# VectorE's order in the first four heads, a split first transfer and eight zero matmuls in an attention and feed-forward kernel on eight cores

**Profiler page.** One profiled execution on the slowest core, in us unless ns is written; L12 is line 12 of the kernel. 1 busy time (PEld: TensorE's weight loads), 2 busy tenths in 40 slices (PEclk: granted clock), 3 DMA queues, 4 the chain that ended last, 5 costly groups with the idle time before them and its releaser, 6 DMA issues.

```text
span 279.5 us, 5461 instructions; the slowest of 8 cores (277.0 to 279.5 us)
## 1 busy us (share of the span) xinstructions
PE 263.7 (94%) x2263; PEld 140.1 (50%) x2263; DVE 221.3 (79%) x388; ACT 150.2 (54%) x203; POOL 92.6 (33%) x59
## 2 busy tenths in 40 slices
PE   3989999899999989979999999999999999999995
PEld 1357455444464436424554455446544654456472
DVE  1458879989979889699979994998777859898734
ACT  1026629466838369665738572957294758530300
POOL 4310005404643329336331733263326330604500
PEclk9999999999999999999999999999999999999999
DMA  7999950667950690890194013801200220000004
GB/s 134 293 342 317 339 183 4 83 202 171 267 193 3 69 339 27 116 286 35 14 247 174 2 14 57 176 2 13 47 1 2 17 42 0 2 2 0 0 2 150
DMA packets 8360, 30.53 MB, mean 109 GB/s; under 512 B 2384, under 2 KB 2960, under 8 KB 6288
## 3 DMA queue, kind: packets, MB, share of 16 engines
q1 hardware_dynamic: 7920, 30.05, 40.9%
q0 software_dynamic: 128, 0.07, 0.3%
q10 hardware_dynamic: 288, 0.07, 0.1%
HBM read 29.11 MB, written 1.08 MB: 108 GB/s over the span
## 4 chain that ended last, share of the span: by engine, by line
PE 71%; DMA 12%; DVE 11%; ACT 2%; issue 1%; SPq 1%; DVEq 0%
PE pP L1122 30%; PE pD L1177 15%; PE pD L1183 7%; PE pP L1110 6%; DMA gall<-group_rows 5%; DMA WQ<-w_pairs 5%; DVE gmax L586 2%; DMA group_rows<-gmax 2%; PE pS L1156 2%; PE pS L1138 1%; PE pA L1055 1%; PE pP L1280 1%; PE pP L1177 1%; PE pD L1055 1%; DVE X L713 1%
## 5 line engine op out<-in xcount | busy, mean ns | idle before, releaser
L1122 PE MATMUL pP<-CHL,WS 128*128 128x512 f16 x480 | 107.1, 379 | 3.0 <-DVE QHL L692 2.1
L1122 PEld LDWEIGHTS pP<-CHL,WS 128*128 128x128 f16 x480 | 45.8, 98 | 57.5 <-ACT WS L409 3.4
L375 POOL TENSOR_TENSOR WS<-WQ,WS 128x1024 f16<-128x1024 f32 x15 | 31.9, 2135 | 67.8 <-ACT WQ L412 67.8
L1177 PE MATMUL pD<-AHL,WS 128*128 128x512 f16 x208 | 49.2, 379 | 2.6 <-DVE X L713 2.6
L375 POOL TENSOR_TENSOR WS<-WD,WS 128x1024 f16<-128x1024 f32 x12 | 26.0, 2164 | 56.0 <-ACT WD L412 56.0
L1177 PEld LDWEIGHTS pD<-AHL,WS 128*128 128x128 f16 x208 | 19.6, 98 | 26.8 <-issue 4.0
L424 ACT ACTIVATE QHL<-pP 128x512 f16<-128x512 f32 x32 | 19.1, 598 | 25.0 <-PE pP L1122 25.0
L1183 PE MATMUL pD<-AHL,WS 128*128 128x512 f16 x104 | 26.7, 379 | 0.0
L692 DVE SCALAR_TENSOR_TENSOR QHL<-pP,QHL 128x512 f16<-128x512 f32 x32 | 22.0, 688 | 5.6 <-ACT QHL L424 4.9
L409 ACT ACTIVATE WS<-WQ,wts 128x1024 f16<-128x1024 f32 x18 | 20.4, 1139 | 5.9 <-DVE wts L660 5.1
L1110 PE MATMUL pP<-WS,CHL 128*128 128x128 f16 x384 | 22.7, 219 | 0.1
(11 more groups left out here) (203 smaller groups left out, 403.1 us busy)
## 6 DMA issues: line engine op xcount, KB each, us to landing
WQ<-w_qkv SPq DMA_DIRECT2D x5, 1536.0 KB, 13.4
WD<-w_dense SPq DMA_DIRECT2D x6, 1024.0 KB, 11.8
tokens_memory<-w_qkv SPq DMA_DIRECT2D x2, 1536.0 KB, 12.7
gall<-group_rows SPq DMA_DIRECT2D x8, 384.0 KB, 6.3
split_memory<-w_dense SPq DMA_DIRECT2D x2, 1024.0 KB, 11.6
WQ<-w_pairs SPq DMA_DIRECT2D x3, 512.0 KB, 10.0
FQ<-q_ffn SPq DMA_DIRECT2D x4, 256.0 KB, 6.8
FB<-w_base SPq DMA_DIRECT2D x4, 256.0 KB, 8.1
```

The costliest lines, as they stand in the source:

```text
L375: pool.tensor_tensor(pair16(i, k, 1), pair32(i, k), pair16(i, k, 0), ALU.subtract).then_inc(low_of_pair(i, k)[0], 1)
L1122: last = mm(pP[t % 2][:, :], WS[i % 2][:, t, w, c, :], CHL[:, h, c, :], start=(c == 0 and w + h == 0), stop=(c == NC - 1 and w == 1))
L1177: mm(pDense(i, c)[:, tokens], WS[i % 2][:, DT + c, w, g, :], attention(i)[:, 0, g, tokens], start=(j == 0 and g == 0 and w == 0), stop=False)
```

**Starting point.**

| what | value |
|---|---|
| time, median of 3 runs | 279.81 us (279.3 to 279.96) |
| time of the profiled execution | 281.28 us |
| its span, slowest core (the others) | 279.5 us (277.0 to 277.9) |
| TensorE busy | 263.7 us, 94% |
| VectorE busy | 221.3 us, 79% |
| ScalarE busy | 150.2 us, 54% |
| GpSimd busy | 92.6 us, 33% |
| chain that ended last | PE 71%, DMA 12%, DVE 11% |

**Computes.**

```python
# x: (128, 32, 512) float32; 8 key/value heads, 4 query heads each, head size 128
c = jnp.einsum('bct,bcd->bdt', x, cond_weights[itok_B_0_15])   # a 32x32 matrix for each sequence
qkv = c @ w_qkv.T
scores = jnp.einsum('bskgd,btkd->bkgst', q, k) / sqrt(128)     # causal, softmax over t
x = x + jnp.einsum('bkgst,btkd->bskgd', softmax(scores), v).reshape(...) @ w_dense.T
y = x @ W.T + 0.5 * (x @ lora_A[itok_B_0_2]) @ lora_B_w.T
x = x + y @ (scale * (qweight - zero_point)).T + bias
```

**Patch.** Three parts. On VectorE and ScalarE the evictions, updates, scale computations and maxima of heads 0 to 3 (and the place of the value eviction on ScalarE for heads 3 to 6) come in another order. The first 256 KB piece of the base matrix comes in two transfers of 128 KB with a semaphore each, and the first fold waits for each half by itself. GpSimd clears a piece of `CHL`, and TensorE runs eight 128x512 matmuls on these zeros, into a bank that is overwritten later, ahead of the first fold.

```diff
-            load_fold(0)
+            sp.dma_start(FQ[:, 0, :].bitcast(i32), q_ffn[0]).then_inc(quant_in[0], 16)
+            for h in range(2):
+                part = slice(h * E // 2, (h + 1) * E // 2)
+                sp.dma_start(FB[:, 0, part], w_first_base[h]).then_inc(base_first[h], 16)
             load_fold(1)
...
+            pool.memset(CHL[:, 0, 0, :], 0.0).then_inc(s["zeros_ready"], 1)
             pool.memset(bd[:, :, :], 0.0).then_inc(s["bd_clear"], 1)
...
+            projected(1, VT)
             exponentials(0)
-            projected(1, VT)
             for i in range(1, KV):
...
-                if i > 1:
+                if i == 2:
                     projected(i, VT)
...
                 probabilities_high(i)
                 if 1 < i < KV - 1:
+                    projected(i + 1, VT)
                     weight_high(i, QKV_PAIRS + 1)
...
-            def scores(i):
+            def scores(i, between=None):
...
                 dve.transpose(pS[:, :], flat(S1[:, :, :])).then_inc(s["s_turned"], 1)
+                if between:
+                    between()
                 dve.wait_ge(s["s_turned"], i + 1)
...
                 scores(0)
+                projected(1, VT)
                 group_max(2, 2)
-                projected(1, VT)
                 projected(1, KT)
...
-                if i > 2:
+                if i > 3:
                     weight_scales(i + 1)
                 if i > 1:
                     attended(i - 1, 0)
                 projected(i, QT)
+                if i == 3:
+                    weight_scales(4)
...
+                if i == 3:
+                    ahead = [None, *ahead]
                 next_max(ahead[0:1] if i > 1 else [])
...
                 elif i == 2:
+                    update(1, 0)
                     weight_scales(3)
                 else:
                     next_max(ahead[3:4])
                 if more:
-                    if i > 1:
+                    if i > 2:
                         update(i - 1, 0)
-                    scores(i)
-                    update(i - 1, 1)
+                        scores(i)
+                        update(i - 1, 1)
+                    else:
+                        scores(i, lambda: update(i - 1, 1))
                     if i == 1:
                         spread_max(1, 2, 0, 3)
-                    next_max(ahead[1:2] if i == 1 else ahead[4:5] if i > 2 else ahead[3:5])
+                    next_max(ahead[1:2] if i == 1 else ahead[4:] if i > 2 else ahead[3:5])
...
             def fold(mc, between=None):
-                pe.wait_ge(base_in[mc], 16)
+                if mc > 0:
+                    pe.wait_ge(base_in[mc], 16)
                 pe.wait_ge(s["ffn_ready"], mc + 1)
                 for ic in range(NC):
+                    if mc == 0 and ic % (NC // 2) == 0:
+                        pe.wait_ge(base_first[ic // (NC // 2)], 16)
...
+            pe.wait_ge(s["zeros_ready"], 1)
+            for n in range(ZEROS):
+                mm(pT[:, :], CHL[:, 0, 0, 0:P], CHL[:, 0, 0, :], start=True, stop=True)
```

More of the change, by code:

```diff
@@ L60, in build_program @@
     w_cond = ext("w_cond", [NCOND, S, S])
-    w_base = ext("w_base", [NC, P, E])
+    w_first_base = ext("w_first_base", [2, P, E // 2])
+    w_base = ext("w_base", [NC - 1, P, E])
     q_ffn = ext("q_ffn", [NC, P, E], i32)
@@ L164, in build_program @@
         names = """wcond_in idx_in la_in lb_in bias_in xt_in out_done
-            rows_ready pool_turn ident16_ready bd_clear bd_ready chain clear_done ones_ready
+            zeros_ready rows_ready pool_turn ident16_ready bd_clear bd_ready chain clear_done ones_ready
             xmax_ready cscale_ready c_done c_hi c_lo
@@ L177, in build_program @@
         quant_in = [ctx.enter_context(nc.semaphore(f"quant_in{c}")) for c in range(NC)]
+        base_first = [ctx.enter_context(nc.semaphore(f"base_first{h}")) for h in range(2)]
         base_in = [ctx.enter_context(nc.semaphore(f"base_in{c}")) for c in range(NC)]
@@ L183, in build_program @@
         IDENT_TURN = 2
+        ZEROS = 8
         out_parts = [(c, slice(0, TOK)) for c in range(NC - 1)] + [
@@ L265, in load_fold @@
                 sp.dma_start(FQ[:, c, :].bitcast(i32), q_ffn[c]).then_inc(quant_in[c], 16)
-                sp.dma_start(FB[:, c, :], w_base[c]).then_inc(base_in[c], 16)
+                sp.dma_start(FB[:, c, :], w_base[c - 1]).then_inc(base_in[c], 16)
             def load_first(k):
@@ L1362 @@
         "w_cond": np.ascontiguousarray(np.asarray(L0_cond_weights)),
-        "w_base": chunks(np.asarray(L0_cond2_W)),
+        "w_first_base": np.ascontiguousarray(np.asarray(L0_cond2_W)[:P].reshape(P, 2, E // 2).transpose(1, 0, 2)),
+        "w_base": chunks(np.asarray(L0_cond2_W))[1:],
         "q_ffn": chunks(np.asarray(L0_ffn_qweight).T),
```

**Outcome.** Run time went up by 8.4%.

| what | before | changed |
|---|---|---|
| time, median of 4 runs (lowest to highest) | 279.56 us (279.2 to 279.96) | 303.13 us (302.45 to 322.19) |
| ratio, 95% interval | | 1.0841 (1.0805 to 1.0877) |
| span of the profiled execution, slowest core (all cores) | 279.5 us | 301.5 us (298.8 to 301.5) |
| mean granted clock of TensorE, by core | 0.998 to 1.0 | 0.893 to 0.899 |
| TensorE busy | 263.7 us | 291.4 us |

The account below looks back on a forecast made before the run. TensorE, busy 94% of the span, was taken to bound the kernel. Removed waits of 5.6 us less 2.2 us returning give 3.4 us; the front costs 0.8 us: 279.8 - 3.4 + 0.8 = 277.2 us, range 275.5 to 279.2 us.

Parts of the forecast that it names:

- the front: Start of the kernel, up to the mixing: a faster fold brings no gain; 0.8 us of cost was put on it.
- a faster fold: First four fold matmuls: 1.88 us possible instead of 3.78, but what follows waits for the block diagonal and first weights.
- a later transfer: In front of the block diagonal and the first weights: the extra transfer costs 0.2 to 0.4 us.
- a stretch at 1.2 GHz behind the new idle time: After TensorE idles before 14.92 us: if it again runs at half rate, the stretch behind costs about 1 us.
- Its rival: Idling before the mixing: half rate to about 24 us costs 3 us, returned waits eat the rest; 280.3 us; slower 0.07.
- the waits that it removes: TensorE's waits for VectorE in the heads: 0.9 us value eviction, 2.6 us X2 updates, 2.1 us query eviction; 5.6 us.
- 2.2 us come back: Waits returning as TensorE arrives earlier: about 1 us in head 2, 0.6 us each in heads 3 and 4.
- the updates of X2: Three TensorE waits in the heads; updates of heads 1 and 2 move earlier, gaining up to 2.6 us.
- the queries: Query eviction in head 3, behind 2.1 us of scales on VectorE: the first query goes ahead, removing a 2.1 us wait.

**Why the prediction was wrong.**

**The main cause.** The change is slower because the chip takes TensorE's granted clock to 0.81 for about 160 us, in answer to how the fold now begins. Eight zero matmuls alone, added to the old kernel, take it from 279.31 to 300.01 us; the changed kernel without them takes 278.24 us. At 0.81 for 160 us TensorE loses 160 x 0.19, about 30 us by this estimate; measured, it is busy 27.7 us longer. Its waits shrink by 5.6 us (12.2 us before, 4.7 of them ahead of the first fold, which the zero matmuls now mostly fill; 6.6 after), and the span of the slowest core grows by the rest, 22.0 us; the time went from 279.56 to 303.13 us.

**What brings it on.** The clock goes by pairs of neighbouring cores (0 and 1, 2 and 3, and so on), so pairs are counted. Real operands are needed: with those of the first two folds set to zero, and nothing else changed, no pair of 32 went down. The place in the program doesn't decide it: the same sequence 7 us later takes the clock down in 14 of 16 pairs. Three gentler ways into the same work leave the clock up, or nearly so: a fold that begins at 1.2 GHz and goes on at 2.4 GHz for over 10 us (0 of 8 pairs), a first fold with zeros in every other 0.86 us (2 of 32), and 7 us of zeros at 2.4 GHz ahead of it (1 of 8). The last two ran on a chip on which the changed kernel was not run, and where the kernel before fell in 5 of 36 pairs. So the form that fits the traced executions is a step: from idling or zeros at 1.2 GHz to real operands, with the clock's rise to 2.4 GHz ahead of the fold or early in its first four instructions. It was put together after the runs, and none isolates it. In the eight profiled executions with a dense fold of real operands and at most eight zero matmuls ahead of it, all 16 pairs in which both cores took at most 3.12 us for the first four fold instructions went down, and none of the 16 pairs did in which a core took 3.4 us or more; only four of these had zeros ahead of the fold. The kernel before starts cold in its trace, with 3.4 to 3.8 us on every core. Why its clock fell all the same in 7 of 140 pairs, in executions without a trace, stays open. That the quantity behind it is the current that the array draws is argued, not shown.

The Trainium skill, "TensorE: Matmul & The Clock Gate", section "Seeing it yourself", tells of a peak-current limiter that takes the clock of a die to 13/16 once three of its cores run dense matmuls, that all-zero operands don't trip. The level (0.81) and the zeros agree with the runs here. What doesn't agree: eight cores run dense matmuls at 1.0 throughout in the kernel before; the clock fell by pairs of cores and not by dies; and it came back after about 160 us under the same load, where the page has it held while the load lasts.

**The step that failed.** The prediction took the front for off the path: a faster fold ends in a wait for the block diagonal and the first weights, so it gains nothing and costs little. The gain was judged rightly: the mixing began at 16.0 us on the slowest core, not earlier than before. (The row that the prediction read for it, the mixing at 14.92 us, shows no wait for the block diagonal; five other cores of that execution show one, of 0.55 to 1.05 us.) The cost was sized at 0.8 us, for a later transfer (0.2 to 0.4 us) and a stretch at 1.2 GHz behind the new idle time (about 1 us), which add to more than that. The mechanism came true too, undersized: on the slowest core TensorE stood still for 2.6 us and its clock was 0.50 at 18 us (on cores 3, 4, 5 and 7 it did not go that low), and the run with zeros for operands, where only this was left, took 1.6 us more than the one without zero matmuls (279.81 against 278.24 us). What was missing is a term, put at nothing: the prediction asked what the early fold would wait for, and not what it would do to the granted clock when all cores begin at full rate. In its place the runs showed 0.81 for about 160 us, 20.7 us with the zero matmuls alone (279.31 to 300.01 us). Its rival knew the clock's lower level, 1.2 GHz, as the way to a slower kernel, and put 3 us on it; what came was another level, for longer.

**The reorder.** The prediction summed the waits that it removes to 5.6 us and let 2.2 us come back, 3.4 us net. Without the zeros the kernel was 1.1 us faster (ratio 0.998, 0.9958 to 1.0002), the split transfer included. The waits went as forecast: without the zeros TensorE no longer waits for the updates of X2, and new waits in heads 2 and 3 are 1.4 us on core 0 and 2.1 us on core 7. On core 7 the scores of head 3 began 2.3 us earlier (124.63 against 126.92 us), on core 3 4.2 us. Two things took it back. First, the waits for X2 and the queries, on the profiled core 0 of the kernel before 4.7 us, were smaller on others (core 7: 2.9 us), and the time is that of the slowest core; the sum was taken from a core that was 2 us longer than the rest. Second, in head 6 a step of 27.76 us from scores to scores became 29.64 us. There, on core 7 without the zeros, one tiny instruction of VectorE took long, beside one of GpSimd, and TensorE waited for what stood behind it:

```profile
194.29 2.13 POOL L383 TENSOR_TENSOR WS<-split_memory,WS 128x1024 f16<-128x1024 f32 x1 [5.34 <-ACT split_memory L420]
194.30 2.15 DVE L589 TENSOR_SCALAR fsum<-fsum 128x3 f32<-128x3 f32 x1
...
197.77 0.68 DVE L701 SCALAR_TENSOR_TENSOR KHL<-pP,KHL 128x512 f16<-128x512 f32 x1
...
198.59 2.75 PE L1147 MATMUL pP<-CHL,WS 128*128 128x512 f16 x12 [1.02 <-DVE KHL L701]
```

In the kernel before, on the same core, the same instruction is the last of these:

```profile
193.14 2.13 POOL L375 TENSOR_TENSOR WS<-split_memory,WS 128x1024 f16<-128x1024 f32 x1 [1.90 <-ACT split_memory L412]
...
194.47 0.69 DVE L692 SCALAR_TENSOR_TENSOR VHL<-pP,VHL 128x512 f16<-128x512 f32 x1 [2.10 <-ACT VHL L424]
...
196.54 0.17 DVE L580 TENSOR_SCALAR fsum<-fsum 128x3 f32<-128x3 f32 x1
```

2.15 instead of 0.17 us holds up the key eviction, and TensorE waits 1.0 us for it and 0.5 us for the query behind it. It was 2.1 us on all eight cores in every traced execution with the new order, and 0.17 us in every one with the old order, so it belongs to the program and not to chance. On all 56 cores of the seven traces with the new order it starts at most 0.06 us after a GpSimd instruction of 2.13 us and ends 0.01 to 0.04 us after it; with the old order that instruction has ended 1.3 us before. So VectorE is held by GpSimd's instruction, as far as traces show it. By the same traces the overlap comes from the change itself: ScalarE now evicts the values of the next head (191.54 us) ahead of the weight scaling that GpSimd waits for (192.04 and 193.08 us); before, the scaling came first (190.88 and 191.93 us) and the eviction after it (193.84 us). No run put this one eviction back alone. Where the clock is down the new order even cost time, 303.37 against 300.76 us for zeros and split with the old order on the same chip: there the old order has only 0.3 us of waits for VectorE in the heads to lose, and the pause in head 6 stays. The rest of these 2.6 us isn't traced.

**What to carry to other kernels.**

Before warming TensorE up ahead of dense work, ask what the first real operands will meet: a warm start on all cores at once can cost far more than the cold microseconds it saves (here over 20 us against about 2), and here those lay off the path anyway. When busy time of TensorE grows far beyond the work added, read the granted clock by windows and by core first, and look at what TensorE did just before it fell. Two ways of letting the load rise gently kept the clock up, or nearly so, here: beginning cold on real operands and mixing zeros into the first fold. Take the worth of a reorder from several cores, not from the slowest alone, and look at what a moved instruction now runs beside on the other engines.

**What the runs showed of the hardware.**

- The clock goes down by pairs of neighbouring cores: in every execution both of a pair or neither.
- In the traced executions it stays at 0.81 for about 160 us, whether it fell at 10 us (back at 168 to 174) or at 18 us (back at about 180). Other executions differ: in the changed kernel's longest run, of 322.19 us, two pairs have a mean clock of 0.82 to 0.83, so they were down nearly throughout, and a pair of 0.93 (first fold half zeros) and one of 0.97 (kernel before) were down for less (estimates from 0.81).
- It falls 4.6 to 5.5 us after the fold's start on cores 0, 2 and 4 of the changed kernel, within the second fold.
- Behind the same eight zero matmuls some cores began the fold at 1.2 GHz (3.78 us for four instructions) and most did not, from execution to execution; in the four pairs traced with such a core both stayed up.
- The fold on zeros instead of real operands left the clock of all 32 pairs up.
- A VectorE instruction on 128x3 elements took 2.1 us when it started just behind a GpSimd instruction of 2.13 us, and 0.17 us where none ran beside it. In the kernel before, another small one (128x2) took 0.85 us on core 0 with 0.83 us of a GpSimd instruction left, and ended 0.02 us behind it. Larger VectorE instructions that ran beside GpSimd were not held: a reduction of 128x1024 took 1.21 us.
